# Loading weights and records one stage earlier in a graph and expert kernel

## What was changed

- A buffer `g.stage` (128 x 4 x 1365 f32) lives from `slot_rows` to the end. It takes the place of the experts' raw up buffer; later it holds the query and key matrices, and part of it is a buffer of the attention weights stage.
- The first up matrix (4 chunks of 682.5 KB) is loaded during `slot_rows`. The query and key matrices (1 MB each) are loaded during `experts`, once the last up matrix is split.
- The edge records `g.edgeS` are loaded in `gcn_tables`, near the kernel's start, third on the SyncE queue.
- In `attention_scores` SyncE loads only the value matrix and the biases. The value matrix is split behind the first tile, and TensorE waits for each of the three matrices by itself.
- In `top_two` the first four x tiles are issued ahead of the weights.

```diff
@@ gcn_tables
             sp.dma_start(prev[:, :, :], g.recD[0:EP, :].rearrange("(t p) c -> p t c", p=P)).then_inc(loaded, 16)
+            sp.dma_start(g.edgeS[:, :, :], g.recS[1:EP + 1, :].rearrange("(t p) c -> p t c", p=P)).then_inc(g.edges, 16)
             sp.wait_ge(copied, 1)
             sp.dma_start(g.rowsD[0, :].rearrange("(t p) -> t p", p=P), turned[:, :]).then_inc(stored, 16)
@@ slot_rows
+        @block.sync
+        def _(sp):
+            up_rows = W_up.rearrange("g h f -> (g h) f")
+            for c in range(g.D // P):
+                sp.dma_start(g.stage[:, c, :], up_rows[c * P:(c + 1) * P, :]).then_inc(g.up_loaded[c], 16)
+            for c in range(g.D // P):
+                sp.wait_ge(g.up_loaded[c], 16)
@@ experts
-        up_raw = ph.sb("up_raw", [P, C, F])
+        up_raw = g.stage
-                if j == 0:
+                if j == 0 and not (isinstance(e, int) and e == 0):
                     for c in range(C):
...
             tiles(sp, X, [(0, load)], R)
+            sp.wait_ge(up_low, X // GR * C)
+            early = g.stage[:, :, :].rearrange("p c f -> p (c f)")[:, 0:2 * C * D].rearrange("p (n c d) -> p n c d", n=2, c=C)
+            for n in range(2):
+                sp.dma_start(early[:, n, :, :], w_next[n].rearrange("(c p) n -> p c n", p=P)).then_inc(g.w_early, 16)
+            sp.wait_ge(g.w_early, 32)
@@ attention_scores
-            sp.dma_start(g.edgeS[:, :, :], g.recS[1:g.EP + 1, :].rearrange("(t p) c -> p t c", p=P)).then_inc(edges, 16)
+            sp.dma_start(raw[2], Wqkv[2].rearrange("(c p) n -> p c n", p=P)).then_inc(weights, 16)
             for n in range(3):
-                sp.dma_start(raw[:, n * C:(n + 1) * C, :], Wqkv[n].rearrange("(c p) n -> p c n", p=P)).then_inc(weights, 16)
                 sp.dma_start(bias[:, n, :], bqkv[n].partition_broadcast(P)).then_inc(weights, 16)
...
-                if isinstance(t, int) and t == 0:
-                    pe.wait_ge(w_low, 1)
                 for n in range(3):
+                    if isinstance(t, int) and t == 0:
+                        pe.wait_ge(w_low, n + 1)
...
-            act.wait_ge(weights, 96)
-            for n in range(3):
-                act.copy(w_hi[:, n, :, :], raw[:, n * C:(n + 1) * C, :]).then_inc(w_high, 1)
+            act.wait_ge(g.w_early, 32)
+            for n in range(2):
+                act.copy(w_hi[:, n, :, :], raw[n]).then_inc(w_high, 1)
...
                 act.copy(x_hi[:, j, :, :], psT[:, :, :]).then_inc(high, 1)
+                if isinstance(t, int) and t == 0:
+                    act.wait_ge(weights, 64)
+                    act.copy(w_hi[:, 2, :, :], raw[2]).then_inc(w_high, 1)
...
-            v.wait_ge(weights, 96)
-            v.wait_ge(edges, 16)
-            for n in range(3):
+            v.wait_ge(g.edges, 16)
+            def lower_weights(n):
                 v.wait_ge(w_high, n + 1)
-                ins = v.tensor_tensor(w_lo[:, n, :, :], raw[:, n * C:(n + 1) * C, :], w_hi[:, n, :, :], ALU.subtract)
-            ins.then_inc(w_low, 1)
+                v.tensor_tensor(w_lo[:, n, :, :], raw[n], w_hi[:, n, :, :], ALU.subtract).then_inc(w_low, 1)
+            for n in range(2):
+                lower_weights(n)
...
                 v.tensor_tensor(x_lo[:, j, :, :], psT[:, :, :], x_hi[:, j, :, :], ALU.subtract).then_inc(low, 1)
+                if isinstance(t, int) and t == 0:
+                    lower_weights(2)
@@ attention_weights
-        c = ph.sb("c", [H, EP])
+        c = g.stage[0:H, :, :].rearrange("p c f -> p (c f)")[:, 0:EP]
@@ top_two
+            for t in range(4):
+                load(t, t)
             sp.dma_start(b1row[:, :], b1.rearrange("e f -> (e f)").rearrange("(o n) -> o n", o=1)).then_inc(weights, 16)
...
+            def load_on(t, j):
+                if not isinstance(t, int) or t >= 4:
+                    load(t, j)
...
-            tiles(sp, NT, [(16, store), (0, load)], R)
+            tiles(sp, NT, [(16, store), (0, load_on)], R)
```

More of the change, by code:

```diff
@@ L1238, in _, with slot_rows @@
             init(v.tensor_tensor_scan(em(upto_tile), em(starts), em(in_tile), 0.0, ALU.mult, ALU.add))
-def slot_rows(nc, g, K, upto_tile, in_tile, tile_of, rest, row):
+def slot_rows(nc, g, K, upto_tile, in_tile, tile_of, rest, row, W_up):
     X, TT = upto_tile.shape[1], upto_tile.shape[2]
@@ L1274, in _, with experts @@
                 step(v.scalar_tensor_tensor(row[:, q, :], tile_of[:, q, :], float(X), expert[:, :], ALU.mult, ALU.add))
-def experts(nc, g, K, tile_of, rest, row, W_up, b_up, W_down, b_down):
+def experts(nc, g, K, tile_of, rest, row, W_up, b_up, W_down, b_down, w_next):
     D, R, Q, X = g.D, 4, tile_of.shape[1], tile_of.shape[2]
@@ L1332, in experts @@
         gm, gx, scattered = ph.sems("gm", 2), ph.sems("gx", 2), ph.sems("scattered", 2)
-        up_loaded, dn_loaded, biases = ph.sems("up_loaded", C), ph.sems("dn_loaded", 2), ph.sem("biases")
+        up_loaded, dn_loaded, biases = g.up_loaded, ph.sems("dn_loaded", 2), ph.sem("biases")
         down_bias, bias_turned, bias_ready, lifted_act, lifted_dve, out_turned = (
@@ L1611, in attention_scores @@
     with Phase(nc, "score") as ph:
-        raw = value[:, 0:3 * C, :]
+        early = g.stage[:, :, :].rearrange("p c f -> p (c f)")[:, 0:2 * C * D].rearrange("p (n c d) -> p n c d", n=2, c=C)
+        raw = (early[:, 0, :, :], early[:, 1, :, :], value[:, 0:C, :])
         w_hi = ph.sb("w_hi", [P, 3, C, D], F32R)
@@ L1634, in attention_scores @@
                                 "projected", "score_step", "waited"))
-        edges, row_turned, row_copied, row_stored, w_high, w_low = (
-            ph.sem(n) for n in ("edges", "row_turned", "row_copied", "row_stored", "w_high", "w_low"))
+        row_turned, row_copied, row_stored, w_high, w_low = (
+            ph.sem(n) for n in ("row_turned", "row_copied", "row_stored", "w_high", "w_low"))
         block = ph.block()
@@ L1651, in _ @@
         def _(pool):
-            pool.wait_ge(edges, 16)
+            pool.wait_ge(g.edges, 16)
             def gather(t, j):
@@ L1672, in _ @@
         def _(pe):
-            pe.wait_ge(edges, 16)
+            pe.wait_ge(g.edges, 16)
             pe.transpose(psT[0:ET, 0, 0:P], g.edgeS[:, :, 0], g.ident[:, :]).then_inc(row_turned, 1)
@@ L1752, in take @@
                 if isinstance(t, int) and t == 0:
-                    v.wait_ge(w_low, 1)
+                    v.wait_ge(weights, 64)
+                    v.wait_ge(w_low, 3)
                 v.wait_ge(projected, 3 * t + 1)
@@ L2040, in _, with load @@
         def _(sp):
+            def load(t, j):
+                r = node_rows(g, t)
+                at_least(sp, finished, t, R)
+                sp.dma_start(xt[0:r, j, :], g.x[bass.ds(t * P, r), :]).then_inc(loaded[j], 16)
+            for t in range(4):
+                load(t, t)
             sp.dma_start(b1row[:, :], b1.rearrange("e f -> (e f)").rearrange("(o n) -> o n", o=1)).then_inc(weights, 16)
@@ L2287, in program @@
         g.node_row = top.sb("node_row", [P, 2, g.NH], I32)
+        g.edgeS = top.sb("edgeS", [P, g.ET, 12])
+        g.edges, g.w_early = top.sem("edges"), top.sem("w_early")
+        g.up_loaded = top.sems("up_loaded", g.D // P)
         with Phase(nc, "gnn0") as mid:
@@ L2295, in program @@
                           n == 2, g.conv[n])
+        g.stage = top.sb("stage", [P, g.D // P, w["L0_ffn_W_up"].shape[2]])
         X = w["L0_ffn_W_router"].shape[1]
@@ L2308, in program @@
                 choose(nc, g, probs, K, upto_tile, in_tile)
-                slot_rows(nc, g, K, upto_tile, in_tile, tile_of, rest, row)
-            experts(nc, g, K, tile_of, rest, row, w["L0_ffn_W_up"], w["L0_ffn_b_up"], w["L0_ffn_W_down"], w["L0_ffn_b_down"])
+                slot_rows(nc, g, K, upto_tile, in_tile, tile_of, rest, row, w["L0_ffn_W_up"])
+            experts(nc, g, K, tile_of, rest, row, w["L0_ffn_W_up"], w["L0_ffn_b_up"], w["L0_ffn_W_down"], w["L0_ffn_b_down"],
+                    [w["L1_gnn_Wq"], w["L1_gnn_Wk"]])
         H = edge_attr_8.shape[1]
         with Phase(nc, "gnn1") as mid:
-            g.edgeS = mid.sb("edgeS", [P, g.ET, 12])
             score = mid.sb("score", [P, g.ET, H])
```

## What the kernel has to compute

```python
edge_index = jnp.stack([src, dst])                       # 5000 edges
x = x + _L0_gnn_ref(_layernorm(x), src, dst, ...)        # 3 graph convolutions
x = x + _L0_ffn_ref(_layernorm(x)[None], ...)[0]         # 32 experts, each takes its best 312 tokens
x = x + _L1_gnn_ref(_layernorm(x), edge_index, ...)      # attention over edges, 8 heads
x = x + _L1_ffn_ref(_layernorm(x)[None], ...)[0]         # best 2 of 8 small experts
# in _L0_ffn_ref: 8 groups of 4 experts share one W_up (512 x 1365)
up = jnp.einsum('gjkh,ghf->gjkf', tok_g, W_up) + b_up[:, None, None, :]
act = jax.nn.silu(up).reshape(E, k, D_FF)
Eout = jnp.einsum('ekf,efh->ekh', act, W_down) + b_down[:, None, :]
# in _L1_gnn_ref
q, k, v = ((x @ W + b).reshape(n, H, DK) for W, b in ((Wq, bq), (Wk, bk), (Wv, bv)))
logits = jnp.einsum('ehd,ehd->eh', q[rows] * scale, k[cols]) + att_bias
```

## Where the time went without the edit

| what | value |
| --- | --- |
| median of three executions | 3928.65 us |
| the profiled execution, and its span | 3931.07 us, 3929.4 us |
| TensorE matmul busy | 3238.0 us (82%) |
| VectorE, ScalarE, GpSimd busy | 2492.0 us, 1346.3 us, 1235.9 us |
| HBM traffic | 319.38 MB read, 126.83 MB written |

### One profiled run, no edit

One profiled execution on the slowest core, in us unless ns is written; L12 is line 12 of the kernel. 1 busy time (PEld: TensorE's weight loads), 2 busy tenths in 40 slices (PEclk: granted clock), 3 DMA queues, 4 the chain that ended last, 5 costly groups with the idle time before them and its releaser, 6 DMA issues. The chain is left out here.

```text
span 3929.4 us, 61612 instructions
## 1 busy us (share of the span) xinstructions
PE 3238.0 (82%) x18274; PEld 2735.7 (70%) x18275; DVE 2492.0 (63%) x5781; ACT 1346.3 (34%) x2520; POOL 1235.9 (31%) x1606
## 2 busy tenths in 40 slices
PE   6845889997774117999999999999779992969999
PEld 1213667776773107999999999999658882857766
DVE  7855877645676874545445444544278886957776
ACT  4633655421111004444444444444211111114443
POOL 4752532223551002232332322322123320025552
PEclk9977999997555558999999999999889995989999
DMA  4313323335993015544444445444221211146663
GB/s 154 101 25 106 106 91 123 102 123 182 302 304 114 0 22 143 143 104 137 140 99 134 117 126 142 106 132 112 50 87 53 59 43 42 64 121 147 158 158 103
DMA packets 250358, 449.57 MB, mean 114 GB/s; under 512 B 65632, under 2 KB 71073, under 8 KB 249591
## 3 DMA queue, kind: packets, MB, share of 16 engines
q1 hardware_dynamic: 176425, 280.66, 21.8%
q0 software_dynamic: 62368, 145.38, 17.0%
q10 hardware_dynamic: 11318, 20.54, 1.4%
HBM read 319.38 MB, written 126.83 MB: 114 GB/s over the span
## 5 line engine op out<-in xcount | busy, mean ns | idle before, releaser
L1432 PE MATMUL experts_psU<-experts_x_hi,experts_up_hi 128*128 128x312 f32 (+1 forms) x1408 | 442.1, 314 | 21.7 <-issue 15.3
L1461 PE MATMUL experts_psY<-experts_hid_hi,experts_dn_hi 128*128 128x312 f32 (+1 forms) x1408 | 439.3, 312 | 0.0
L1433 PE MATMUL experts_psU<-experts_x_lo,experts_up_hi 128*128 128x312 f32 (+1 forms) x1408 | 435.9, 310 | 0.0
L1434 PE MATMUL experts_psU<-experts_x_hi,experts_up_lo 128*128 128x312 f32 (+1 forms) x1408 | 434.8, 309 | 0.0
L1462 PE MATMUL experts_psY<-experts_hid_lo,experts_dn_hi 128*128 128x312 f32 (+1 forms) x1408 | 431.6, 307 | 0.0
L1463 PE MATMUL experts_psY<-experts_hid_hi,experts_dn_lo 128*128 128x312 f32 (+1 forms) x1408 | 430.1, 305 | 0.0
L1391 POOL DMA_INDIRECT experts_xg<-xn,experts_token_i x96 | 123.2, 1283 | 664.3 <-DVE experts_token_i L1558 644.7
L1597 DVE TENSOR_TENSOR experts_hid_lo<-experts_hid,experts_hid_hi 128x312 fp32r<-128x312 f32 (+1 forms) x352 | 161.3, 480 | 250.7 <-ACT experts_hid L1524 250.7
L1522 ACT ACTIVATE experts_hid_hi<-experts_psU,experts_bup 128x312 fp32r<-128x312 f32 (+1 forms) x352 | 183.3, 521 | 319.2 <-PE experts_psU L1434 317.4
L1432 PEld LDWEIGHTS experts_psU<-experts_x_hi,experts_up_hi 128*128 128x128 f32 (+1 forms) x1408 | 264.4, 188 | 23.2 <-issue 20.5
L1589 DVE TENSOR_TENSOR experts_dn_lo<-experts_dn_raw,experts_dn_hi 128x1536 fp32r<-128x1536 f32 (+1 forms) x128 | 207.9, 1624 | 98.3 <-ACT experts_dn_hi L1500 98.2
(11 more groups left out here) (402 smaller groups left out, 8117.8 us busy)
## 6 DMA issues: line engine op xcount, KB each, us to landing
experts_dn_raw<-in_L_ffn_W_down SPq DMA_DIRECT2D x96, 768.0 KB, 4.6
conv<-gcn_diff SPq DMA_DIRECT2D x120, 256.0 KB, 2.9
experts_up_raw<-in_L_ffn_W_up SPq DMA_DIRECT2D x32, 682.5 KB, 8.5
index_xt<-in_x SPq DMA_DIRECT2D x78, 256.0 KB, 2.7
route_xt<-in_x SPq DMA_DIRECT2D x78, 256.0 KB, 5.0
x<-route_xt SPq DMA_DIRECT2D x78, 256.0 KB, 4.5
xn<-route_xn ACTq DMA_DIRECT2D x78, 256.0 KB, 4.7
two_xt<-x SPq DMA_DIRECT2D x78, 256.0 KB, 2.8
```

The source lines that it names most:

```text
L1432: pe.matmul(acc, up_hi[:, c, cols], x_hi[:, c, :], start=(c == 0), stop=False)
L1433: pe.matmul(acc, up_hi[:, c, cols], x_lo[:, c, :], start=False, stop=False)
L1434: mm = pe.matmul(acc, up_lo[:, c, cols], x_hi[:, c, :], start=False, stop=(c == C - 1))
L1461: pe.matmul(acc, dn_hi[0:w, m, cols], hid_hi[0:w, m, :], start=(m == 0), stop=False)
```

## Measured

New time over old: 0.9944, so faster.

The changed kernel takes 3907.91 us (median of five, 3903.44 to 3910.71) against 3928.65 us: a ratio of 0.9944 with a 95% interval of 0.993 to 0.9958, or 21 us less. The profiled execution took 3908.36 us, its span is 3906.6 us (3929.4 before), so the two traces differ by 22.8 us.

The account below looks back on a forecast made before the run. The prediction took waits for transfers at four stage beginnings as what the change acts on, with loop throughput untouched; earlier starts summed as 7 + 15 + 4 - 1 = 25 us, hence 3904 us, range 3894 to 3915.

Parts of the forecast that it names:

- That nothing else is touched, the loops least of all: Whole kernel: no stage's throughput changes, steady loops of expert stage and attention scores run the same instructions; only four stage beginnings change.
- Scores, forecast 15 us: Start of attention scores: gathers start about 5 us earlier, overlapped by the lowering of two matrices; 15 us gained.
- the first statistics at 2851: Start of attention scores: VectorE's first statistics come near 2851, where before it lowered the weights until 2868.2.
- forecast 2.3: Start of attention scores: the value matrix, lowered behind the first tile, adds 2.3 us back there.
- Expert stage, forecast 7 us: Start of expert stage: up chunks load a stage earlier, up casts finish before the gather lands; first product 7 us earlier.
- shrinks a little: Expert stage: the chain from gather to first product, about 9 us, stays or shrinks a little.
- Last stage, forecast 4 us: Start of last stage: with x first GpSimd starts about 5 us earlier, weights and VectorE's preparation slip; 4 us gained.
- Near the kernel's start, forecast 1 us lost: Adjacency stage: edge records, many small packets, sit ahead of the short store it waits for; 1 us lost.
- The way to slower: Early record load holds the adjacency store by 5 us, loops give back saved starts, down loads pace experts; 3932 us, slower 0.02.

## Afterwards

### Why the prediction was right, and which terms were mis-sized

The kernel got 21 us faster (3928.65 to 3907.91 us; ratio 0.9944, 0.993 to 0.9958). The prediction said 3904 us with a range of 3894 to 3915, from four terms: 7 us at the start of the expert stage, 15 at the start of the scores, 4 at the start of the last stage, 1 lost near the kernel's start.

The main cause is the start of the attention scores. There ScalarE waited 13.55 us for six weight and bias transfers, VectorE then split three matrices for 6.7 us, and only then took the first statistics. With the query and key matrices and the edge records already in place the first projection starts 22.9 us after the stage's first issue instead of 39.1. With the score stage alone put back as it was, all else changed, the kernel took 3926.1 us: 18 of the 21 us gone, 15.7 of them in the time to the first projection (38.6 us).

- That nothing else is touched, the loops least of all: right. Busy times are the same within 1.1 us. The expert loop (first to last up product) took 1304.1 us before and 1305.7 after, inside the 1303.8 to 1306.4 us of all eight traces of this study.
- Scores, forecast 15 us, measured 16.2: the mechanism and the size are right. The forecast had the first statistics at 2851, about 11 us after the old start; they come 8.8 us after the stage's first issue instead of 27.9. From there to the first projection it takes 14.1 us instead of 11.3, since the value matrix is split in between: 2.8 us given back (forecast 2.3). Loading only query and key late again made the first projection 7.8 us later (30.7 us), loading only the records late 3.2 us later (26.1 us). About half of the gain therefore needs no early matrices. It comes with ScalarE's wait for two matrices instead of six transfers together with the early records (casting starts 10.3 us after the first issue instead of 19.2); moving the value matrix's split behind the first tile takes 2.2 us off and puts 2.8 us back. The forecast didn't take these parts from each other.
- Expert stage, forecast 7 us, measured 5.4, and 5.2 when the up matrix alone was loaded late again (36.3 us to the first product against 31.2). Over all traces the first product comes 29.2 to 31.2 us in with the matrix early (six traces) and 36.3 and 36.6 us with it late, so the term is worth 5.1 to 7.3 us and the forecast lies at the upper end. It has two parts: the gather lands 21.8 to 23.7 us after the first issue instead of 26.5 and 27.3, and the chain behind it takes 7.5 us instead of 9.3 and 9.8, because ScalarE and VectorE are through with the up matrix. The forecast had room for the second part only as "shrinks a little".
- Last stage, forecast 4 us, measured 1.8 in one pair of traces. The forecast's step was that with the x tiles first GpSimd starts 5 us earlier and the slip of the weights takes back only 1 us; the size of that slip is what failed. GpSimd does start 6.2 us earlier, but the weights land 12.6 us after the first issue instead of 8.0. The statistics of the first tile stand behind the preparation that needs those weights and come only 1.2 us earlier (17.5 us in instead of 18.7). With the x tiles alone put behind the weights again the weights landed after 8.1 us and the stage took 431.7 us to the last sum instead of 429.7; but with x first other traces took up to 431.1 us, and one, where the weights landed after 18.0 us, took 436.0, so a gain of this stage isn't clear of the spread. With the preparation moved behind four tiles' statistics, the first statistics came 9.6 us after the first issue, and the kernel took 3906.25 us, no measurable gain: TensorE's first hidden product then started 30.6 us in instead of 25.4, because the splitting of the biases that it needs stood behind the fourth tile's statistics.
- Near the kernel's start, forecast 1 us lost, measured 1.1: with the records' load ahead of the short store of the edge rows SyncE issues the next load 2.4 us after the store instead of 1.3 (10.3 to 11.5 us in all). With the records loaded late it was 10.2 us again. Counted from that stage's first issue the loss is 1.5 us (18.7 to 20.3).
- The way to slower, a store held by 5 us and starts given back in loops, didn't happen: the store's piece grew by 1.1 us, and the expert loop stayed inside its spread.

In the last stage the gathers of GpSimd and the weight loads of SyncE were under way together. The Trainium skill, "DMA: Bandwidth & Descriptors", section "Queues, rings and completion order", says that each DMA engine takes turns between the queues it has work for, packet by packet. The trace agrees that both made progress: until the weights had landed, GpSimd's queue took 30.6% of the DMA engines' time and SyncE's 66.1%, and before the change SyncE's alone took 79.1%. That the gathers made the weights late is not shown. The four x tiles (1 MB) also stand ahead of the weights, put off their issue by 1.8 us, and make up most of the added bytes (2.13 MB on SyncE's queue against 1.23 MB before, 0.61 MB on GpSimd's), and no run separates the two.

Left open: how the 8.4 us of the scores that need no early matrices divide between the narrower wait and the early records, and what made the last stage's weights late, x tiles or gathers; neither was tried apart. The pieces' sum (22.3 us) and the medians' difference (20.7 us) don't contradict each other: the interval of the ratio is 16.5 to 27.5 us.

### What to carry to other kernels

At a stage's start, find which transfer ends the first consumer's wait and what stands in front of it in that consumer's program: here a wait for six transfers before anything was split held the stage by 16 us, and about half of that went without loading the matrices any earlier, by waiting for two of them only and having the small records there before. A load moved to an earlier stage gives what the next one in line leaves: 5 to 7 us for a 2.8 MB matrix whose stage waits for a gather both before and after. Putting one load ahead of another in the same stage moved the wait to the one behind it: GpSimd started 6.2 us earlier, and VectorE's first statistics came 1.2 us earlier. A gain of 1 to 2 us in one pair of traces is worth holding against the same stretch in other traces first: here kernels with the same order of issue differed by up to 6.4 us in that stage (429.6 to 436.0).

### What the runs showed of the hardware

- With a load of 5120 records of 48 bytes ahead of a short store, the load that waits for the store was issued 2.4 us after it instead of 1.3 (2.1 to 2.6 us in the five traces with the records ahead, 1.3 in the three without). When those records were loaded first in the score stage, they had landed 4.9 us after their issue.
- With the same order of issue the last stage's weights landed 12.6 us after its first issue in one trace and 18.0 us in another, although GpSimd's gathers were issued at the same distance from the first issue within 0.1 us. The second shows it in VectorE's wait:

```profile
3480.21 1.77 SPq L2062 DMA_DIRECT2D two_xt<-x  x4
...
3498.24 0.28 DVE L2209 CAST two_b1parts<-two_b1row 1x256 bf16<-1x256 f32 x1 [17.35 <-DMA two_wt<-in_L_ffn_router_w]
```

That trace is the 3922.03 us execution of the kernel with late query and key matrices, the slowest of its four. Why the loads took 5.4 us longer there isn't settled.
- GpSimd's instructions got longer while VectorE was splitting matrices. In the scores of the changed kernel VectorE splits from 2836.94 to 2841.43; in that time an index copy took 1.50 us instead of 0.2, and this gather took 2.20 us against about 1 us for the others:

```profile
2840.08 2.20 POOL L1675 DMA_INDIRECT score_xt<-x,score_idx  x1 [0.81 <-POOL score_idx L1671]
```

With the query and key matrices loaded late, the same gathers ran while VectorE was idle, and with more loads under way, and took 0.95 to 1.05 us each. So full queues aren't what made them longer. The two long ones belong to the second tile; the first tile's gathers were issued before them.
